# Low parts moved from GpSimd to VectorE, and a reordered front, in a gated attention and mixture-of-experts kernel

**Profile.** The page is one execution under the profiler, slowest core; times in us unless marked ns, Lnnn a source line. Parts: engine busy times, 40 slices in busy tenths (PEclk is TensorE's granted clock), DMA queues, the critical chain, the costliest instruction groups (busy, mean ns, idle before and its releaser), DMA issues.

```text
span 88.7 us, 1072 instructions; the slowest of 8 cores (86.0 to 89.5 us)
## 1 busy us (share of the span) xinstructions
PE 76.7 (87%) x329; PEld 57.4 (65%) x329; DVE 60.2 (68%) x132; ACT 43.2 (49%) x59; POOL 53.4 (60%) x62
## 2 busy tenths in 40 slices
PE   6539999986799999999999962999999989879880
PEld 2039768734598788787887532767888657546750
DVE  4260426959210178999049999999969999992560
ACT  2305080543901295999998990063789950000000
POOL 6109909525537990009507999999808994899100
PEclk9996555599955599999999999579999999999999
DMA  0899999999991029900002365437797197946003
GB/s 8 254 245 262 310 289 325 316 332 284 310 279 43 0 83 397 407 0 0 0 0 100 137 240 196 170 111 257 259 381 275 41 386 266 351 157 237 0 0 118
DMA packets 5909, 17.35 MB, mean 196 GB/s; under 512 B 912, under 2 KB 1552, under 8 KB 5904
## 3 DMA queue, kind: packets, MB, share of 16 engines
q0 software_dynamic: 3456, 11.54, 37.0%
q1 hardware_dynamic: 2160, 5.46, 21.4%
q10 hardware_dynamic: 288, 0.30, 1.0%
HBM read 7.19 MB, written 0.26 MB: 84 GB/s over the span
## 4 chain that ended last, share of the span: by engine, by line
POOL 31%; DMA 25%; issue 13%; PE 13%; DVE 12%; POOLq 3%; ACT 0%
DMA up_hi<-in_up 20%; POOL dn_lo L368 12%; POOL g_lo L452 8%; POOL g_hi L435 5%; DMA x_s<-in_x_tok 5%; PE banks L936 4%; POOLq L140 3%; POOL up_hi L414 3%; PE banks L932 2%; PE banks L933 2%; PE banks L915 2%; POOL rstd L410 1%; POOL rstd L423 1%; PE banks L898 1%; PE banks L893 1%
## 5 line engine op out<-in xcount | busy, mean ns | idle before, releaser
L892 PE MATMUL banks<-x_hi,up_hi 128*128 128x512 f32 x34 | 15.2, 447 | 0.9 <-DVE up_lo L356 0.9
L368 POOL TENSOR_TENSOR dn_lo<-dn_raw,dn_hi 128x512 fp32r<-128x512 f32 (+1 forms) x8 | 11.2, 1418 | 6.8 <-DVE vw L746 6.7
L898 PE MATMUL banks<-x_lo,up_hi 128*128 128x512 f32 x34 | 14.8, 441 | 0.0
L893 PE MATMUL banks<-x_hi,up_lo 128*128 128x512 f32 x34 | 14.5, 428 | 0.0
L936 PE MATMUL banks<-g_lo,dn_hi 128*128 128x512 f32 x30 | 10.4, 428 | 4.5 <-DVE g_lo L666 2.8
L666 DVE TENSOR_TENSOR g_lo<-own,g_hi 128x1024 fp32r<-128x1024 f32 x5 | 12.4, 2472 | 2.6 <-DMA g_hi<-own 2.6
L356 POOL TENSOR_TENSOR up_lo<-up_raw,up_hi 128x512 fp32r<-128x512 f32 (+1 forms) x7 | 9.6, 1372 | 6.7 <-DMA up_hi<-in_up 6.7
L522 ACT ACTIVATE own<-banks 128x1024 f32<-128x1024 f32 x10 | 10.0, 1030 | 7.2 <-PE banks L898 7.2
L932 PE MATMUL banks<-g_hi,dn_hi 128*128 128x512 f32 x30 | 12.1, 402 | 0.0
L933 PE MATMUL banks<-g_hi,dn_lo 128*128 128x512 f32 x30 | 11.9, 396 | 0.0
L526 ACT ACTIVATE own<-own 128x1024 f32<-128x1024 f32 x10 | 10.5, 1067 | 0.0
(11 more groups left out here) (168 smaller groups left out, 136.1 us busy)
## 6 DMA issues: line engine op xcount, KB each, us to landing
g_hi<-own POOLq DMA_DIRECT2D x8, 512.0 KB, 3.2
g_hi<-up_raw POOLq DMA_DIRECT2D x4, 512.0 KB, 3.6
dn_raw<-in_dn SPq DMA_DIRECT2D x3, 640.0 KB, 16.5
dn_hi<-dn_raw POOLq DMA_DIRECT2D x3, 640.0 KB, 4.4
up_raw<-in_up SPq DMA_DIRECT2D x3, 512.0 KB, 8.0
g_hi<-dn_raw POOLq DMA_DIRECT2D x3, 512.0 KB, 3.2
up_hi<-in_up POOLq DMA_DIRECT2D x5, 256.0 KB, 14.3
up_raw<-in_up SPq DMA_DIRECT2D x1, 640.0 KB, 11.8
```

The costliest lines, as they stand in the source:

```text
L368: eng.tensor_tensor(dn_lo[:, at, :], dn_raw[:, DN_PIECES[p], :], dn_hi[:, at, :].bitcast(F32), ALU.subtract).then_inc(s_dnlo[p], 1)
L892: pe.matmul(h, up_hi[:, i, :], x_hi[:], start=True, stop=False)
L893: pe.matmul(h, up_lo[:, i, :], x_hi[:], start=False, stop=False)
L898: ins = pe.matmul(h, up_hi[:, i, :], x_lo[:], start=False, stop=True)
```

**Timings so far.**

- time, median of 3 runs: 91.8 us (91.58 to 92.78)
- the profiled execution's own time: 91.29 us
- its span on the cores: 86.0 to 89.5 us
- PE / VectorE / GpSimd / ScalarE busy, core of the page (span 88.7 us): 76.7 / 60.2 / 53.4 / 43.2 us
- converting and other GpSimd-issued DMA: 11.54 MB, 37.0% of 16 engines' span

**Task.**

```python
# x: (64, 64, 128), ctx: (64, 64, 128); H = 128, head dim 8, 64 experts of 64, shared 256
def attention(query, key, mask):              # query = layernorm(x), key = value = ctx
    q, k, v = query @ Wq + bq, key @ Wk + bk, key @ Wv + bv
    scores = q @ k.T / sqrt(128)
    scores = (scores - mean(scores)) / (std(scores, ddof=1) + 1e-8)
    scores = scores + where(mask, -1e-32, 0)
    return tile(softmax(scores) @ v, 16) @ Wout + bout

def ffn(x):                                   # x = layernorm of the sum below
    scores = sigmoid(x @ router_w.T)
    # best 4 of 8 groups by their top 2 of (scores + bias), then top 8 experts of those
    # combine[t, e] = 2.5 * score / sum of the chosen scores
    routed = sum_e combine[:, e] * (relu(x @ up[e])**2 @ down[e])
    return routed + relu(x @ shared_up)**2 @ shared_down

x = x + tanh(g_xattn) * attention(layernorm(x), ctx, mask)
out = x + tanh(g_ffn) * ffn(layernorm(x))
```

**Change tried.** The two orders of the front differ in this: x and pb are loaded by ScalarE's queue and the context by SyncE's; the up weights' loads wait for the context, the down weights' loads for the last converting DMA of the up weights. TensorE transposes q before k's centred tile, does `m2` and the centred x after the scores, and the bias products after the context's values. ScalarE converts two pieces of the up weights where it had one, so that GpSimd's DMAs convert five and not six. The attention's output product stands ahead of the first up product, not after the second pair, and the transposition of the combine weights after pair 8, not 10. GpSimd makes the low parts of up pieces 6 and 7 after the combine weights; of the low parts of the down weights (eight pieces) the first four are made on VectorE, one after each of the gated tiles 1 to 4; VectorE makes 11 of the 15 g_lo instead of 9.

```diff
-ATTENTION_OUT = 1
-ROUTED_WEIGHTS = 10
+ROUTED_WEIGHTS = 8
-WARM = [6, 1, 2]
-UP_HI_CAST = 2
-UP_LO_EARLY = 7
+WARM = [8, 1, 1, 3, 1]
+UP_HI_CAST = 3
+UP_LO_EARLY = 6
-DN_EARLY = 2
-LO_DVE = (1, 3, 5, 6, 8, 10, 11, 13, 15)
+LO_DVE = (1, 2, 3, 5, 6, 8, 9, 11, 12, 14, 15)
+DN_DVE = 4
...
         def _(sp):
-            sp.dma_start(x_s[:], x_tok).then_inc(l_x, 16)
             sp.dma_start(pa_s[:], pa).then_inc(l_pa, 16)
-            sp.dma_start(pb_s, pb).then_inc(l_pb, 16)
+            sp.dma_start(ctxT[:], ctxT_in).then_inc(l_ctx, 16)
+
+            sp.wait_ge(l_ctx, 16)
             for c, units in enumerate(UP_CHUNKS):
                 sp.dma_start(up_raw[:, units, :], up[:, units, :]).then_inc(l_up[c], 16)
+            sp.wait_ge(s_hicast[-1], 16)
             for c, units in enumerate(DN_CHUNKS):
                 sp.dma_start(dn_raw[:, units, :], dn[:, units, :]).then_inc(l_dn[c], 16)
...
             pool.wait_ge(s_v2, 1)
             pool.tensor_tensor(rstd2[:], v2[:], neg_half[:], ALU.pow).then_inc(s_rstd2, 1)
-            for p in range(UP_LO_EARLY, len(UP_PIECES)):
-                up_low(pool, p)
             for c in range(len(DN_CHUNKS)):
...
             pool.wait_ge(s_comb, 1)
-            for p in range(DN_EARLY):
-                dn_low(pool, p)
-            late = list(range(DN_EARLY, len(DN_PIECES)))
+            for p in range(UP_LO_EARLY, len(UP_PIECES)):
+                up_low(pool, p)
+            late = list(range(DN_DVE, len(DN_PIECES)))
             for j in range(FULL_FIRST, FULL_FIRST + HI_AHEAD):
                 high(j)
-                for _ in range(DN_EARLY):
-                    dn_low(pool, late.pop(0))
...
             for j in range(SHARED, NPAIR + G_LEAD):
                 if j < NPAIR:
                     gated(j)
+                if j - SHARED < DN_DVE:
+                    dn_low(dve, j - SHARED)
                 if SHARED <= j - G_LEAD:
                     low(j - G_LEAD)
...
+            pe.wait_ge(s_z, NT)
             pe.matmul(bias_ps, wout_c, par("bv"), start=True, stop=False)
             pe.matmul(bias_ps, cmat[:, 0:H], par("bout"), start=False, stop=True).then_inc(s_biasp, 1)
             pe.matmul(bias_o_ps, par("wout"), par("bv"), start=True, stop=True).then_inc(s_biasp, 1)
...
-            def attention_out():
-                for i in range(2):
-                    ins = attention(o_ps[:, HALF[i]], i, slice(H, 2 * H), i == 0, False)
-                ins.then_inc(s_att, 1)
+            for i in range(2):
+                ins = attention(o_ps[:, HALF[i]], i, slice(H, 2 * H), i == 0, False)
+            ins.then_inc(s_att, 1)
...
             for j in range(1, AHEAD):
                 up_product(j)
-                if j == ATTENTION_OUT:
-                    attention_out()
```

More of the change, by code:

```diff
@@ L266, in build @@
         m2_ps = o_ps[:, 0:2 * H]
-        bias_ps, bias_o_ps = bkB[:, 0:1], bkB[:, 1:2]
+        bias_ps, bias_o_ps = banks[:, 3, 0:1], banks[:, 3, 1:2]
         q_n = y_ps
@@ L273, in build @@
         vw_ps = [bank.rearrange("p (j c) -> p j c", c=2 * H) for bank in (o_ps, bkB)]
-        pT_ps = [bkA[:, 0:P], banks[:, 0, 0:P]]
-        x2h_ps = [x2c_ps[:, HALF[0]], banks[:, 3, HALF[1]]]
+        pT_ps = [banks[:, 2, 0:P], banks[:, 0, 0:P]]
+        x2h_ps = [x2c_ps[:, HALF[0]], bkA[:, HALF[1]]]
         ss_ps = bkA[:, 0:NT]
@@ L457, in _ @@
         def _(act):
-            act.dma_start(ctxT[:], ctxT_in).then_inc(l_ctx, 16)
+            act.dma_start(x_s[:], x_tok).then_inc(l_x, 16)
+            act.dma_start(pb_s, pb).then_inc(l_pb, 16)
             act.dma_start(mask_u8[:], mask).then_inc(l_mask, 16)
@@ L469, in _ @@
             act.activation(wout_c, par("wout"), ACT.Identity, bias=nmean[:]).then_inc(s_wc, 1)
[L471 to L478, removed]
             act.wait_ge(l_ctx, 16)
@@ L482, in _ @@
             act.copy(rw_hi[:], par("rwT")).then_inc(s_rwhi, 1)
-            up_high(act, act.copy, 1)
+            act.wait_ge(s_qTp, 1)
+            act.copy(qT[:], qT_ps).then_inc(s_qT, 1)
+            act.wait_ge(s_kgp, 2)
+            act.copy(kg[:], kg_ps).then_inc(s_kg, 1)
+            act.wait_ge(s_m2p, 1)
+            act.wait_ge(s_tg, 1)
+            act.activation(m2[:], m2_ps, ACT.Copy, scale=tg[:, 0:1]).then_inc(s_m2, 1)
+            for p in range(1, UP_HI_CAST):
+                up_high(act, act.copy, p)
             for i in range(2):
@@ L580, in _ @@
             dve.tensor_tensor(q_n, y_ps, rstd1[:].unsqueeze(2).to_broadcast([P, NT, D]), ALU.mult).then_inc(s_qn, 1)
+            dve.wait_ge(s_zero, 6)
+            dve.wait_ge(s_qn, 1)
+            dve.tensor_tensor(q_pad[:, :, 0:D], q_n, par("bq").unsqueeze(1).to_broadcast([P, NT, D]),
+                              ALU.add).then_inc(s_q, 1)
             dve.wait_ge(s_kcp, 1)
-            dve.wait_ge(s_zero, 6)
             dve.tensor_copy(kc_pad[:, :, 0:D], kc_ps).then_inc(s_kc, 1)
@@ L586, in _ @@
                 dve.tensor_copy(kc_blk[rows, :, b, :], kc_ps[rows]).then_inc(s_kcb, 1)
-            dve.wait_ge(s_qn, 1)
-            dve.tensor_tensor(q_pad[:, :, 0:D], q_n, par("bq").unsqueeze(1).to_broadcast([P, NT, D]),
-                              ALU.add).then_inc(s_q, 1)
             dve.wait_ge(l_mask, 16)
@@ L599, in _ @@
             dve.tensor_scalar(var_s[:], qgq, 1.0 / (SEQ - 1), 0.0, ALU.mult, ALU.max).then_inc(s_var, 1)
[L601 to L604, removed]
             up_high(dve, dve.tensor_copy, 0)
@@ L624, in _ @@
                                   ALU.mult).then_inc(s_pn, 1)
+            dve.wait_ge(s_biasp, 2)
+            dve.wait_ge(s_tg, 1)
+            dve.tensor_scalar(bias_c[:], bias_ps, tg[:, 0:1], None, ALU.mult).then_inc(s_bias, 1)
+            dve.tensor_scalar(bias_o[:], bias_o_ps, par("bout"), tg[:, 0:1], ALU.add, ALU.mult).then_inc(s_bias, 1)
             dve.wait_ge(s_rwhi, 1)
@@ L793, in _ @@
             ins.then_inc(s_xTp, 1)
+            keep_warm(banks[:, 3, :], WARM[1])
             pe.wait_ge(l_ctx, 16)
@@ L809, in _ @@
                       start=True, stop=True).then_inc(s_kcp, 1)
-            pe.wait_ge(l_pb, 16)
-            pe.wait_ge(s_wc, 1)
-            pe.matmul(m2_ps, par("wvT"), wout_both, start=True, stop=True).then_inc(s_m2p, 1)
+            pe.wait_ge(s_q, 1)
+            pe.transpose(qT_ps, q_pad[:].rearrange("p t d -> p (t d)"), ident[:]).then_inc(s_qTp, 1)
             pe.wait_ge(s_kc, 1)
@@ L821, in _ @@
             ins.then_inc(s_kgp, 1)
-            pe.wait_ge(s_q, 1)
-            pe.transpose(qT_ps, q_pad[:].rearrange("p t d -> p (t d)"), ident[:]).then_inc(s_qTp, 1)
-            keep_warm(x2c_ps, WARM[1])
+            keep_warm(x2c_ps, WARM[2])
             pe.wait_ge(s_qT, 1)
@@ L833, in _ @@
             ins.then_inc(s_su, 1)
+            pe.wait_ge(l_pb, 16)
+            pe.wait_ge(s_wc, 1)
+            pe.matmul(m2_ps, par("wvT"), wout_both, start=True, stop=True).then_inc(s_m2p, 1)
+            for i in range(2):
+                pe.matmul(x2h_ps[i], cmat[:, 0:H], xT[:, HALF[i]], start=True, stop=False)
+            pe.wait_ge(s_m2, 1)
+            pe.wait_ge(s_ctxv, 1)
+            for i in range(2):
+                for b in range(2):
+                    ins = pe.matmul(vw_ps[i][:, b, :], ctxT_v[:, i, b, :], m2[:], start=True, stop=True)
+                ins.then_inc(s_vwp, 1)
+            pe.wait_ge(s_z, NT)
             pe.matmul(bias_ps, wout_c, par("bv"), start=True, stop=False)
@@ L837, in _ @@
             pe.matmul(bias_o_ps, par("wout"), par("bv"), start=True, stop=True).then_inc(s_biasp, 1)
-            pe.wait_ge(s_m2, 1)
-            pe.wait_ge(s_ctxv, 1)
-            for i in range(2):
[L842 to L854, removed]
+            keep_warm(banks[:, 2, :], WARM[3])
             for i in range(2):
@@ L858, in _ @@
                 pe.transpose(pT_ps[i], p_n[:, 2 * i:2 * i + 2, :].rearrange("p t k -> p (t k)"), ident[:]).then_inc(s_pTp, 1)
+            pe.wait_ge(s_vw, 1)
+            keep_warm(o_ps, WARM[4])
             def attention(out, i, cols, start, stop):
```

**Predicted.** The prediction took the late routing and VectorE's wait for the transposition to hold the end back, then VectorE and GpSimd to pace the tail: 91.8 - 4.5 + 4.8 - 3.6 = 88.5 us; predicted 88.4, between 85.4 and 91.2.

**After the run.** The kernel now needs 8.7% less time.

The changed kernel takes 83.96 us (median of 4 runs, 83.8 to 84.12), the kernel before 91.69 us in the same comparison (91.58 to 92.78): the ratio is 0.913, with a 95% interval of 0.906 to 0.920. It is 7.7 us faster. The profiled execution took 83.8 us, with spans of 78.7 to 81.7 us on the cores, against 86.0 to 89.5 us before.

What follows compares the result with a forecast made beforehand.

Steps and rivals of the forecast that it cites:

- the reordered front I count as neutral: Front: x and the context load sooner but more TensorE work stands ahead of the probabilities, so no gain or loss counted.
- 4.5 us for the start: Start of gating on VectorE: near 42 us instead of 46.69, by earlier transposition and the attention output taken off that stretch.
- The routing starts late: Front: rstd2 runs only after GpSimd's low part of up piece 6; put ahead, combine weights come about 2 us earlier.
- VectorE and GpSimd pace the tail: Tail after gating starts: VectorE busy 12.2 of 14 us and GpSimd 11.5, against TensorE's 12.4.
- plus 4.8 minus 3.6 us: Tail: VectorE's added passes cost 4.8 us; less waiting for GpSimd and fewer stretched passes give 3.6 us back.
- the forecast's fear: Tail: VectorE becomes the only limit, its 4.8 us paid in full, earlier start yields only 2 us; time 94 us.

**Why the prediction was right in direction and wrong in size.**

The forecast was 88.4 us (its sum gives 88.5), between 85.4 and 91.2; the kernel took 83.96 us against 91.69 before. Of the 4.5 us between sum and result, 2.6 lie in the start of gating, which came 7.1 us sooner and not 4.5, and 1.9 behind it, where the forecast had 1.2 us more and the runs show 0.7 us less. "Gating" below is VectorE's multiplication of each pair's activations by the routed combine weights, pair 1 being the first that has to wait for their transposition; x_hi is the rounded copy of the activations with which the up products begin.

**The main cause, shown.** Gating of pair 1 begins 7.1 us sooner on the slowest core, at 39.6 us instead of 46.7, and everything behind takes nearly as long as it did: from that start to the end of the span every core needs 42.8 to 43.2 us before and 42.0 to 42.1 us after. The parts were told apart by runs. The new division of the low parts alone left the time where it was (ratio 1.006 to the kernel before, 1.001 to 1.012). The division together with the combine weights transposed after pair 8 and not 10 gave 0.965, and the new front on top of both gave 0.913. With the transposition put back after pair 10 in the full change, the ratio was 0.968.

**The step that failed: "the reordered front I count as neutral".** The forecast had 4.5 us for the start, from the transposition two up pairs earlier (2.8 us) and the attention's output product out of its way (1.9 us). Nothing stood in the sum for the new front, which with that product was worth (0.965 - 0.913) x 91.7 = 4.8 us. Two things were missed.

- The loads. With x first on ScalarE's queue, the context early on SyncE's, and the down weights' loads held back, x_hi comes at a median of 18.8 us over the cores; with only the loads put back it is 21.1 us, and the kernel took 85.79 us. On the slowest core, which sets the time, x_hi comes at 21.0 us and came at 22.3 us before.
- The clock. In the kernel before, on core 0, TensorE was busy for 2.52 of the 4 us from 20 to 24 us, and was then granted 0.55 and 0.60 of its clock, for 8 us in which it had no idle time:

```profile
20.00:24.00 4.00, 2.52 (x18) 1.92 (x17) 2.52 (x3) 2.64 (x5) 1.84 (x2) 1.00 1.04 299
...
24.00:28.00 4.00, 4.00 (x18) 3.77 (x18) 0.57 (x3) 0.37 (x1) 2.13 (x3) 0.55 0.70 204
28.00:32.00 4.00, 4.00 (x16) 3.32 (x16) 1.00 (x2) 2.06 (x3) 4.00 (x4) 0.60 0.01 2
```

At full clock the same work would have taken (0.55 + 0.60) x 4 = 4.6 of these 8 us, so the low clock cost 3.4 us on the way to the transposition. The same estimate, summed over 20 to 36 us, can be made for every core, and the time from x_hi to the start of gating follows it (us; number of cores in brackets):

| kernel | nothing lost to the clock | 1.5 to 1.7 us lost | 3.4 us lost |
|---|---|---|---|
| before | none | 22.8 (4) | 24.4 to 24.9 (4) |
| before, with the new division and the transposition after pair 8 | none | 20.0 (3) | 21.6 to 21.9 (5) |
| changed, but the attention's output product behind up pair 1 | 18.4 (1) | 20.0 to 20.4 (4) | 21.6 to 22.1 (3) |
| changed | 18.0 to 18.6 (4) | 18.5 to 19.1 (4) | none |

From the first row to the second, the two pairs are worth 2.8 us, as the forecast had them. Along a row, the clock is worth 1.6 us or a little more a step in the first three kernels and up to 1.1 us in the changed one. The attention's output product ahead of the up products fills part of the wait for x_hi, and in the profiled execution no core loses 3.4 us any more; with the product behind up pair 1 again three did, and the kernel took 86.3 us. The change does not end the low clock, though. On its slowest core, core 2, TensorE still stood idle for most of 16 to 20 us, before x_hi, and was then granted 0.61:

```profile
16.00:20.00 4.00, 1.54 (x6) 0.66 (x5) 3.03 (x12) 2.45 (x7) 3.30 (x3) 0.96 0.98 314
20.00:24.00 4.00, 4.00 (x22) 3.91 (x21) 1.93 (x3) 2.44 (x5) 1.69 (x2) 0.61 0.50 170
```

Nor does the busy time alone settle what a core is granted: with the product put back, TensorE was busy for 7.02 of the 8 us from 16 to 24 us on both core 1 and core 2, and the one then lost nothing and the other 1.7 us. From slowest core to slowest core the 7.1 us are by this estimate 1.3 from the earlier x_hi, 1.8 from the clock (3.4 us lost before, 1.6 after), 2.8 from the transposition's place, and 1.2 left, about what the output product takes at full clock (the eight matmul records of the same form ahead of x_hi took 1.13 us). So the two terms of the forecast brought 4.0 of their 4.5 us, and the 3.1 us it missed are the loads and the clock. By the Trainium skill, TensorE: Matmul & The Clock Gate, section What's actually happening, the clock has two levels, set by how busy TensorE has just been; the traces agree in that TensorE had idle time (1.48 and 2.46 of 4 us) ahead of the low stretches shown here.

**"The routing starts late" as the first thing that holds the end back: right as a delay, wrong as the limit.** The forecast saw that rstd2, which the combine weights need, stood behind the low part of up piece 6 and ended at 29.84 us. That is so, and with the division alone, where rstd2 no longer stood behind that piece, the combine weights came 2.4 us sooner on core 1, about the 2 us forecast. It bought nothing. In the kernel before they were ready at 39.36 us and were transposed only at 46.06 us, when TensorE had come to that place in its queue, and VectorE had 5.04 us of slack; with the division alone VectorE only waited longer (4.28 us instead of 2.33 on core 1), and gating started at 44.60 us against 44.50. A chain with slack before its use was read as critical because the chain that ended last runs through it; the idle time in front of its consumer, which named the transposition, said otherwise. After the change this chain does count. On the slowest core VectorE has the combine weights at 36.8 us, gates pair 0 without a pause, and begins pair 1 at 39.60 us, 0.5 us after the transposition has ended (timeline of that core; L746 ends the combine weights, the next row is pair 0):

```profile
36.12 0.69 DVE L746 TENSOR_TENSOR vw<-w_sel,w_all 128x512 f32<-128x512 f32 x1
36.73 2.95 DVE L656 TENSOR_TENSOR own<-own,ctxT 128x512 f32<-128x512 f32 x2
```

On six of the eight cores VectorE no longer waits for the transposition at all. Had the combine weights come at 39.36 us there, gating could not have begun before some 42 us (an estimate from these rows; no run put rstd2 back behind up piece 6 in the changed kernel).

**"VectorE and GpSimd pace the tail": right; the sum plus 4.8 minus 3.6 us: its second term was too small.** The tail did not grow by 1.2 us, it shrank by 0.7. VectorE's added passes cost what was said, 2 x 1.21 us and four of 0.68 us, some 5.1 us. But before the change VectorE lost 2.0 us idle and 6.8 us in g_lo passes stretched beside GpSimd: nine of them took 12.4 + 4.1 + 1.2 = 17.7 us, where nine of 1.21 us are 10.9. After it the eleven took 9.2 + 3.6 + 3.5 = 16.3 us, 3.0 more than 13.3, four dn_lo passes took 3.1 us where four of 0.68 are 2.7, and there is no idle time. That is 5.4 us back, not 3.6, and leaves 0.4 of the 0.7 us unexplained. Groups of VectorE from 39 to 86 us, core 3 before, then core 2 after:

```profile
L666 DVE TENSOR_TENSOR g_lo<-own,g_hi 128x1024 fp32r<-128x1024 f32 x5 | 12.4, 2477 | 1.8 <-DMA g_hi<-own 1.8
L658 DVE TENSOR_TENSOR up_raw<-up_raw,banks 128x1024 f32<-128x1024 f32 x4 | 4.8, 1212 | 0.2 <-ACT up_raw L526 0.2
L666 DVE TENSOR_TENSOR g_lo<-up_raw,g_hi 128x1024 fp32r<-128x1024 f32 x3 | 4.1, 1373 | 0.0
...
L666 DVE TENSOR_TENSOR g_lo<-dn_raw,g_hi 128x1024 fp32r<-128x1024 f32 x1 | 1.2, 1214 | 0.0
```

```profile
L666 DVE TENSOR_TENSOR g_lo<-own,g_hi 128x1024 fp32r<-128x1024 f32 x6 | 9.2, 1530 | 0.0
...
L666 DVE TENSOR_TENSOR g_lo<-up_raw,g_hi 128x1024 fp32r<-128x1024 f32 x3 | 3.6, 1211 | 0.0
...
L666 DVE TENSOR_TENSOR g_lo<-dn_raw,g_hi 128x1024 fp32r<-128x1024 f32 x2 | 3.5, 1746 | 0.0
L367 DVE TENSOR_TENSOR dn_lo<-dn_raw,dn_hi 128x512 fp32r<-128x512 f32 x4 | 3.1, 767 | 0.0
```

The gating passes (L658), which read their weights from `banks`, keep 1.21 us throughout; the g_lo passes, which read two tiles of SBUF, are the ones that stretch, up to 4.64 us. The Trainium skill, SBUF — State Buffer, section SBUF: two separate sides, says that VectorE and GpSimd share one port pair, taken for a whole instruction by whoever comes first, and that a VectorE operation with two SBUF inputs needs it against a GpSimd operation that reads SBUF; the trace agrees in both groups. Of the forecast's fear, that VectorE would become the only limit and its added work be paid in full, the first half came true (36.47 of 36.47 us busy) and the second did not, since it lost as much less beside GpSimd.

**The division is worth something only once gating starts early.** With the new front and the transposition after pair 8, the old division took 85.25 us (ratio 0.929 against 0.913), 1.5 us more. On the kernel before it was worth nothing. The stretch behind the start shows the same: 42.0 to 42.1 us with the new division and pair 8, 43.3 to 43.5 with the new division and pair 10 (seven cores of eight), 42.8 to 43.5 with the old division and pair 8, and 42.0 to 42.3 (seven cores) with the new division and pair 8 behind the old front. With pair 10 in the changed kernel, TensorE stands for up to 3.1 us before a split down product because g_lo is not there, against 0.8 us with pair 8, and the up products behind it in the queue stand too; that this makes the stretch longer is likely and was not tested.

The parts of the change do not add: put back one at a time, the place of the transposition costs 5.0 us, the loads 2.7, the attention's output product 2.9 and the division 1.5 (by the ratios, whose intervals reach 1 to 2% to either side), which is more than the whole of 7.7 us. The order of TensorE's other products in the front, and the number of warming products (whose results nobody reads, issued to keep TensorE busy), were not tried by themselves; their share of the front's 4.8 us is open.

**What to carry to other kernels.**

When two engines pace a long tail, find the instruction that starts it and what that waits for, and compare start-to-end on every core: if it is a constant, a microsecond at the start is a microsecond at the end, while shifting work between the two engines may do nothing. A chain that ended last is not yet a chain to shorten: look at the slack before its consumer, above all where that consumer sits in another engine's fixed queue, and look again once that queue is mended, since the slack may be gone. Independent work belongs into TensorE's wait ahead of a long dense run. Here its place was worth 0 to 2 us apart from the clock, and up to 3.4 us by the clock behind it, though not in every execution, so look at all cores and all runs before giving it a price.

**What the runs showed that I had not expected.**

The clock gain around x_hi is above. There is a second one ahead of it: the eight records of L846 (L844 after), 128 x 256 with the same operands, took 3.70 to 3.76 us on every core before, and 1.89 us on five cores of the changed kernel and 2.67 to 2.90 us on the other three. The timeline of core 3 before, and then of core 3 after:

```profile
15.38 3.76 PE L846 MATMUL banks<-m,ctxT_v 128*128 128x256 f32 x8
```

```profile
12.98 1.89 PE L844 MATMUL banks<-m,ctxT_v 128*128 128x256 f32 x8
```

The granted clock reads 1.00 in both stretches:

```profile
15.00:19.00 4.00, 4.00 (x12) 3.28 (x13) 3.24 (x16) 1.08 (x3) 3.64 (x3) 1.00 1.07 330
```

```profile
12.90:14.90 2.00, 2.00 (x12) 1.77 (x11) 1.90 (x9) 1.37 (x4) 2.00 (x2) 1.00 0.99 249
```

On core 0 before, the same line also took 3.76 us, with a granted clock of 0.50 to 0.57 in the record. So core 3's reading of 1.00 ahead of 20 us can't be taken at its word, and lengths of like matmuls are the better witness there. The two slowest cores after the change, 2 and 6, seem to be slow for a reason of the new front, though no run took it out: on core 2, ScalarE's conversion of up piece 2 waited 2.8 us for its load and ran ahead of the exponentials, and x_hi came at 21.0 us; on core 5 it waited 0.2 us, and x_hi came at 17.5.
